# VectorE's side work in a loop over attention heads: ahead of the rotary cosines instead of behind them

### What does this kernel compute?

```python
Q, K, V = (_lora_proj(h, w, A, B) for each of q, k, v)      # B x 512 x 2048
Q = _apply_rope(Q, cos, sin)        # x * cos + rotated(x) * sin
K = _apply_rope(K, cos, sin)
valid = (j <= i) & (j >= i - WIN + 1)                        # WIN = 64
scores = jnp.einsum('bhqd,bhkd->bhqk', Q, K) / math.sqrt(DH)
attn = jax.nn.softmax(scores + mask, axis=-1)
out = jnp.einsum('bhqk,bhkd->bhqd', attn, V)
out = _lora_proj(out, wo, oA, oB)
...
routing_weights = jax.nn.softmax(x @ gate_w.T)               # of the second layer's experts
topk_w, topk_ids = jax.lax.top_k(routing_weights, 4)
```

### What does the change do?

The four groups of side work that `aside(h - 1)` ran in pass `h`, behind the two cosines of head `h + 2`, now stand at the end of pass `h` itself. Since pass `h + 1` begins with its cosines, each piece of side work changes places with the two cosines next to it; the rest of the order is the same. The last pass, too, reaches the code now, but no side work is due in it.

```diff
-            def aside(h):
-
-                for t in tiles_at(GATE_AT, h - 1):
-                    finish(t)
-                for t in tiles_at(FOLLOW_AT, h - 2):
-                    best(t)
-                tables(h - T0)
-                for b in tiles_at(SPREAD_AT, h):
-                    spreads(slice(TPB * b, TPB * (b + 1)))
-
             for h in range(NH):
                 ahead = h + 2 < NH
                 if ahead:
                     cosine(h + 2, 0)
                     cosine(h + 2, 1)
                 else:
                     shared_low(2 * (h - (NH - 2)))
-                if h:
-                    aside(h - 1)
                 for b in tiles_at(SPREAD_AT, h - 2):
                     scales(b + 2, slice(TPB * b, TPB * (b + 1)))
                 if h + 1 < NH:
...
                 probs_out(h)
                 if not ahead:
                     shared_low(2 * (h - (NH - 2)) + 1)
+                for t in tiles_at(GATE_AT, h - 1):
+                    finish(t)
+                for t in tiles_at(FOLLOW_AT, h - 2):
+                    best(t)
+                tables(h - T0)
+                for b in tiles_at(SPREAD_AT, h):
+                    spreads(slice(TPB * b, TPB * (b + 1)))
             output_low(NH - 1)
```

### What did one profiled run look like?

The page is one execution under the profiler, slowest core; times in us unless marked ns, Lnnn a source line. Parts: engine busy times, 40 slices in busy tenths (PEclk is TensorE's granted clock), DMA queues, the critical chain, the costliest instruction groups (busy, mean ns, idle before and its releaser), DMA issues.

```text
span 1173.4 us, 21240 instructions
## 1 busy us (share of the span) xinstructions
PE 1013.1 (86%) x6229; PEld 683.9 (58%) x6229; DVE 864.6 (74%) x2233; ACT 676.9 (58%) x1720; POOL 613.1 (52%) x596
## 2 busy tenths in 40 slices
PE   4966798946788899899999999999977999999984
PEld 2544543424356667567667666777763668885442
DVE  4576565846487868877767899999965787775677
ACT  1623343524567766776876656766655777775332
POOL 0468464620576467555545545665632245552774
PEclk9979997977999999999999999999999999999997
DMA  9767499968355256231010101200018545553443
GB/s 343 302 202 286 88 314 308 299 228 272 60 130 126 90 114 123 53 91 46 18 56 37 37 37 37 81 32 12 2 61 269 165 122 147 145 141 95 133 120 99
DMA packets 96956, 156.00 MB, mean 133 GB/s; under 512 B 12208, under 2 KB 67248, under 8 KB 94032
## 3 DMA queue, kind: packets, MB, share of 16 engines
q1 hardware_dynamic: 77120, 115.48, 29.7%
q0 software_dynamic: 19728, 39.21, 15.0%
HBM read 104.91 MB, written 45.02 MB: 128 GB/s over the span
## 4 chain that ended last, share of the span: by engine, by line
PE 52%; DVE 13%; issue 9%; POOL 6%; ACT 6%; DMA 6%; DVEq 4%; POOLq 2%; ACTq 1%; SPq 1%
PE ps L1068 7%; PE ps L1234 5%; PE ps L1128 4%; PE ps L1081 4%; PE ps L1097 4%; PE ps L1116 3%; PE ps L1180 3%; PE ps L883 3%; PE ps L1197 3%; POOL arena L2292 2%; PE ps L1252 2%; ACT arena L1482 2%; DVEq L1941 2%; DMA arena<-z_d 1%; PE ps L1224 1%
## 5 line engine op out<-in xcount | busy, mean ns | idle before, releaser
L2299 POOL TENSOR_TENSOR arena<-arena 64x512 f32<-64x512 f32 x128 | 133.6, 1044 | 172.5 <-DVE arena L1946 168.8
L2292 POOL TENSOR_TENSOR arena<-arena 128x512 f32<-128x512 f32 x128 | 172.3, 1361 | 57.3 <-ACT arena L1459 56.0
L1068 PE MATMUL ps<-arena 128*128 128x512 f16 x768 | 178.4, 383 | 0.0
L2337 POOL DMA_INDIRECT wvo<-xn_d,idx x79 | 75.7, 958 | 113.8 <-PE ps L1224 97.6
L1482 ACT ACTIVATE arena<-arena 128x192 f32<-128x192 f32 x256 | 112.9, 443 | 37.2 <-DVEq L1941 37.1
L1068 PEld LDWEIGHTS ps<-arena 128*128 128x128 f16 x768 | 75.5, 99 | 92.2 <-issue 3.5
L1458 ACT ACTIVATE arena<-ps 64x512 f32<-64x512 f32 x128 | 76.0, 593 | 65.3 <-DVE arena L1918 60.9
L1924 DVE TENSOR_TENSOR arena<-arena 128x512 f32<-128x512 f32 x128 | 95.6, 787 | 17.0 <-POOL arena L2292 17.0
L1097 PE MATMUL ps<-arena 128*128 128x192 f32 x512 | 98.2, 336 | 9.8 <-DVE arena L1924 8.0
L1081 PE MATMUL ps<-wvo,arena 128*128 128x512 f16 x384 | 94.7, 383 | 10.5 <-issue 6.9
L1128 PE MATMUL ps<-wvo,arena 128*128 128x256 f16 x768 | 97.1, 279 | 6.2 <-DVE arena L1958 3.3
(11 more groups left out here) (293 smaller groups left out, 2186.5 us busy)
## 6 DMA issues: line engine op xcount, KB each, us to landing
arena<-wqk_d SPq DMA_DIRECT2D x16, 1024.0 KB, 5.3
arena<-in_wgu SPq DMA_DIRECT2D x32, 384.0 KB, 7.9
y_d<-wvo SPq DMA_DIRECT2D x79, 128.0 KB, 2.4
z_d<-wvo SPq DMA_DIRECT2D x8, 1024.0 KB, 4.2
z_d<-wvo SPq DMA_DIRECT2D x2, 4096.0 KB, 26.9
arena<-in_wdn SPq DMA_DIRECT2D x32, 192.0 KB, 11.3
arena<-z_d SPq DMA_DIRECT2D x12, 512.0 KB, 4.5
arena<-z_d POOLq DMA_DIRECT2D x12, 512.0 KB, 7.9
```

Source lines behind the costliest of these rows:

```text
L1068: last = pe.matmul(ps[s][:, :], wqk[gg][:, s * DC + c, w, hh * DH:(hh + 1) * DH], hx[bb][:, :, x, c * P:(c + 1) * P], start=(c == 0 and w ...
L2292: nc.gpsimd.tensor_tensor(qk_s[:, s], qk_s[:, s], sin, ALU.mult).then_inc(sin_done, 1)
L2299: nc.gpsimd.tensor_tensor(pm[u][rows, at:at + SEQ].rearrange("p (t n) -> p t n", t=TPB), pp[u][rows, :, at:at + P], ri[rows].unsqueeze(2). ...
```

### How fast was the old version?

| | |
|---|---|
| median of 3 runs | 1170.98 us (1168.74 to 1175.18) |
| profiled execution | 1175.18 us, span 1173.4 us |
| PE busy | 1013.1 us (86%) |
| DVE busy | 864.6 us (74%) |
| ACT busy | 676.9 us (58%) |
| POOL busy | 613.1 us (52%) |
| `cosine` (L1918), DVE | 128 x 683 ns |
| `turned` (L1924), DVE | 128 x 787 ns |
| `masked` (L1938), DVE | 256 x 350 ns |
| half copies of `swap` (L1458, L1459), ACT | 128 x 593 ns and 128 x 588 ns |
| `output_high` (L1475), ACT | 64 x 597 ns |
| exponentials (L1482), ACT | 256 x 443 ns |

### What did the forecast say?

The prediction took TensorE to bind the list passes and VectorE's own loop to bind stretches of the table and `finish` heads. Its terms, 13 + 9 + 3 - 5 = +20 us, gave 1190 us, with a range of 1172 to 1206.

### What happened to the run time?

The edit cost 1.2% of the run time.

The changed kernel takes 1184.34 us as the median of 4 runs (1181.33 to 1187.52), against 1170.87 us: a ratio of 1.0118, with an interval of 1.0078 to 1.016. It is 13.5 us slower.

A forecast was written before the change was run, and what follows sets the result against it.

The forecast's parts named there:

- TensorE binds the list passes before, and the other two engines just keep up: Sixteen heads building gather lists, kernel before: TensorE repeats a head every 8.35 us; VectorE and ScalarE just keep up.
- The new loop takes 9.25 us, 0.9 more than before, 13 us over the sixteen passes: List passes: cosine, copies, high part, exponentials, probabilities and side work in series, 9.25 against 8.35 us; 14 us, slack takes 1.
- The table passes, which build the routing tables ahead of the lists, lose 9 us: Eight heads with long tables: each loses about 1.1 us, 9 us together.
- The passes with `finish` lose 3 us, most of it absorbed: Twelve heads with `finish`, standing singly or in short runs: most of their loss is absorbed, 3 us remain.
- VectorE's wait for the projection, ahead of the cosines, gives 5 us back: Wait ahead of the cosines, 15.6 us over 21 heads: side work fills a third of it, a gain of 5 us.
- The strongest way to the other side: Side work fills all that wait, later copies fit two heads' slack: up to 10 us faster, 1161; chance of over 0.5% faster 0.10.
- The sum, +20 us: Whole kernel: list passes 13, tables 9, `finish` 3, less 5 for the filled wait, makes +20 us.
- The table term: Eight heads with long tables: a loss of about 1.1 us each, 9 us in the sum.
- the 5 us set against it: VectorE's wait for the projection ahead of the cosines: a third of 15.6 us gained back, 5 us.

### Why was the prediction right in sign and range, and where its terms were not?

The main cause: a pass is one turn of the loop over heads. In the sixteen passes that build the gather lists, VectorE's side work of 2.3 us used to stand behind the cosines, and ScalarE's four half copies (`swap`), which wait for the cosines, ran under it. Moved ahead of the cosines, it stands in series with them. Side work, cosine, four copies, the high part of the output, four exponentials and both halves of the probabilities then form one closed loop of VectorE and ScalarE, 8.95 us long, where TensorE alone needs 8.35 us a pass. These passes took 143.41 us instead of 131.07 by VectorE's marks, 12.3 us more (11.4 by TensorE's), of 13.5 us in all. With only the side work of these passes moved the kernel took 1183.3 us; with only it put back it took 1175.03 us. And one more copy, 0.47 us of ScalarE's time in each of these passes, brought every one of them to 9.43 or 9.44 us in the changed kernel, 0.48 us more (1193.79 us in all), while in the kernel before it changed nothing that can be measured (ratio 1.001, with an interval of 0.9973 to 1.0047).

Point by point:

- *TensorE binds the list passes before, and the other two engines just keep up.* Right for TensorE: the chain of before held it alone there. ScalarE had more to spare than that says. The high part waited 1.64 us for TensorE in the kernel before, and a further 0.5 us on ScalarE in each pass cost nothing. In these passes of the changed kernel TensorE is still the busiest engine, yet it no longer sets them. Here are 140 us of them, with the busy time of PE, PEld, DVE, ACT and POOL in this order, then the granted clock:

```profile
727.00:867.00 140.00, 131.36 (x837) 91.93 (x836) 120.19 (x337) 88.77 (x239) 71.50 (x63) 1.00 0.07 27
```

  Perfetto Trace Analysis of the Trainium skill, under Identifying the Most-Contended Engine, takes the engine with the highest occupancy as the bottleneck, but judges TensorE by MFU and the busy time of its weight loads, since it holds matmul busy time to be no good measure of how close a kernel is to roofline. The trace agrees in part: judged so, VectorE (120.2 us) stands ahead of the weight loads (91.9 us), and VectorE is one half of the loop. The other half, ScalarE, is busy for only 88.8 of the 140 us, and an added copy on it still moved the time by all of its length.
- *The new loop takes 9.25 us, 0.9 more than before, 13 us over the sixteen passes.* The mechanism was right, the loop's length 0.3 too high (its terms add up to 9.21). From start to start its links are: first cosine 0.70, four copies 2.44, high part 0.50, exponentials 2.00, ScalarE's half of the probabilities until VectorE's half 0.42, VectorE's half 0.61, side work 2.28; together 8.95. I had added durations, of which neighbours overlap by about 0.1 (the high part lasts 0.60 us, and the first exponential starts 0.50 us after it), and took the side work at the 2.46 us of before. So it is 0.60 us a pass; 16 times 8.35 is 133.6 us, and the changed kernel's 143.41 us are 9.8 more. The other 2.5 us of the difference come from the marks: the kernel before went through several of the first list passes in less than 8.35 us (7.19 and 7.26 us for two), but only on VectorE, whose start of `probs_out` moved from 1.5 to 4.0 us ahead of TensorE's attention. TensorE repeated every 8.35 us from the first of these passes on. By its marks the sixteen took 132.25 us before, the last of them 7.05 us, and 143.61 us after.
- *The table passes, which build the routing tables ahead of the lists, lose 9 us.* This step failed: they lost 0.84 us. The longer chain is there too, but the term left out what the move does to GpSimd. In the old place the side work ran while GpSimd multiplied by the sines, since copies and sines follow the cosines. In the new place the sines come later. Two casts of 64 columns show it, first in the kernel before, with GpSimd's line, then in the changed kernel:

```profile
716.66 0.82 DVE L2067 CAST arena<-arena 128x64 int32<-128x64 f32 x1
717.40 1.31 DVE L2068 CAST row<-arena 128x64 uint32<-128x64 f32 x1
...
716.16 2.49 POOL L2292 TENSOR_TENSOR arena<-arena 128x512 f32<-128x512 f32 x2 [0.73 <-ACT arena L1459]
```

```profile
716.22 0.19 DVE L2067 CAST arena<-arena 128x64 int32<-128x64 f32 x1
716.33 0.19 DVE L2068 CAST row<-arena 128x64 uint32<-128x64 f32 x1
```

  The second cast of before ends at 718.71, 0.06 us behind the two sines. The nine pieces of side work that build the tables took 31.6 us before and 23.7 us after, 7.9 us less, which makes up for most of the predicted 9. With the sine cut out of these passes of the kernel before, and nothing moved, they took 20.7 us. The 3 us between 20.7 and 23.7 are, by the trace, a smaller hold of the same kind: in the new place GpSimd's product over the probabilities runs under the start of the side work, and a product of 128 x 64 on VectorE (L2010) took 1.06 us under it instead of 0.22. That the new place lengthens the chain here as well is supported by one comparison: passes 33 to 44 took 90.55 us with the sine cut and the side work in its old place, and 100.15 us in the changed kernel, 9.6 us more, of which the side work itself is 3. The cut sine also spares waits elsewhere, so this is no exact price. The page SBUF — State Buffer of the Trainium skill, under Who interferes with whom, says that VectorE and GpSimd share a pair of ports, and that whichever starts first holds it for its whole instruction: casts can need it, and an instruction with two inputs in SBUF needs it against a GpSimd instruction that reads SBUF. The traces agree: the second cast took 0.19 us or 1.31 us, with the same data.
- *The passes with `finish` lose 3 us, most of it absorbed.* The two traces show 1.7 us. In the six runs whose side work there was ahead, passes 0 to 33 took 307.6 us each; in the four where it was behind, 302.4 to 305.8 us, 304.5 in the mean. So 3 us is what the runs bear out, with that scatter.
- *VectorE's wait for the projection, ahead of the cosines, gives 5 us back.* The wait over the whole loop fell by 5.9 us (16.6 to 10.7). Most of that, 8.5 to 3.6 us, lies in passes 0 to 33, and these took longer all the same. No run shows that any of it reached the end.
- *The strongest way to the other side*, side work that fills all of the wait and copies that stay within the slack of two heads: it didn't happen. The wait shrank by 5.9 of 16.6 us only, and there was no slack of two heads left to spend: the first of the sixteen list passes already took 8.95 us.
- *The sum, +20 us, against 13.5.* The table term was 8 us too high, and the 5 us set against it show up nowhere as a gain of their own. That the two stood on opposite sides is luck; it brought the sum closer to the measured time than its terms were.

The first two attempts to shorten the loop missed their numbers. With ScalarE's high part of the output put ahead of its copies, a list pass took 8.76 us, not 8.45: VectorE's `turned` was then held for 1.74 instead of 0.69 us while GpSimd's sine ran. With the sine cut as well it took 8.73 us; by the waits in its trace, the new order had closed a loop through TensorE's attention and the bank of the next projection, which no run tested. Neither speaks against the loop of 8.95 us, but by themselves they would not have shown it either; the lengthened chain did. TensorE's visible wait of 0.52 us a pass for that bank was a symptom: with the projection placed later the wait went and nearly every pass stayed at 8.95 us. That kernel took 1192.05 us, of which new waits explain 3.4 us and the rest is open.

### What carries over to other kernels?

When an in-order engine has side work to place in a loop, ask what other engines start once its main work is done: side work belongs behind the instruction that releases them, not ahead of it, even if it would fill a wait there. Add up each closed loop over engines from start to start, and compare it with the period of the engine that binds now; here 0.6 us of difference, sixteen times, was most of the result. To test such a loop, lengthen one link rather than reorder it: a reordering closes loops of its own.

### What did the runs show of the hardware?

A small operation of VectorE can take a microsecond longer while GpSimd works on SBUF: a cast of 128 x 64 took 1.31 us under the sine and 0.19 us free of it, and `turned` (128 x 512, both inputs in SBUF) 1.74 us and 0.69 us. In the kernel before, the side work of the nine table pieces took 31.6 us with the sines and 20.7 us with them cut, and with them cut the kernel was 5 us faster. In these traces it shows only as longer durations on VectorE, not as a wait. GpSimd's times change as well: two sines took 3.04 us in the list passes of the kernel before, where VectorE's comparisons of `chunk` run beside them, and 2.50 us in the changed kernel, where they don't. No run isolates that direction.
